# Transformer block on eight cores: 3 instead of 12 weight-cast pieces are queued per step of the first LayerNorm stage

**Profiler page.** The page is one execution under the profiler, slowest core; times in us unless marked ns, Lnnn a source line. Parts: engine busy times, 40 slices in busy tenths (PEclk is TensorE's granted clock), DMA queues, the critical chain, the costliest instruction groups (busy, mean ns, idle before and its releaser), DMA issues.

```text
span 5098.9 us, 53687 instructions; the slowest of 8 cores (5058.7 to 5098.9 us)
## 1 busy us (share of the span) xinstructions
PE 3764.7 (74%) x15040; PEld 1492.6 (29%) x15040; DVE 1969.8 (39%) x3364; ACT 1605.4 (31%) x2501; POOL 182.7 (4%) x341
## 2 busy tenths in 40 slices
PE   3300067999689898889892467999789988888883
PEld 3300031122134333333331332122133333333331
DVE  1210002477333352452544131466533254452554
ACT  3300022466233232331321432466423132241330
POOL 1111111100000000000000000000000000000000
PEclk9999986599799999999995568589889999999997
DMA  5544555420132434243332102000123333333332
GB/s 117 100 84 85 90 95 100 84 40 1 50 132 108 156 146 154 111 153 137 139 122 74 42 17 50 1 1 1 50 100 132 137 135 120 150 149 141 149 112 83
DMA packets 97347, 490.26 MB, mean 96 GB/s; under 512 B 12000, under 2 KB 12032, under 8 KB 55088
## 3 DMA queue, kind: packets, MB, share of 16 engines
q1 hardware_dynamic: 59680, 385.93, 20.4%
q0 software_dynamic: 37392, 100.89, 11.3%
HBM read 486.81 MB, written 58.72 MB: 107 GB/s over the span
## 4 chain that ended last, share of the span: by engine, by line
PE 60%; DMA 25%; issue 6%; DVE 5%; ACT 3%; SPq 0%; POOL 0%; DVEq 0%; ACTq 0%; POOLq 0%
PE ps L945 27%; DMA castslot<-w 12%; DMA w1r<-scrW 9%; PE ps L1009 8%; PE psOT L577 7%; PE psS L669 6%; PE psBC L600 3%; PE psOT L630 3%; PE psC L512 1%; PE psC L464 1%; PE psA_r L361 1%; DMA rowsl<-rows 1%; PE psA_tr L341 1%; PE ps L893 1%; DMA arena<-x 1%
## 5 line engine op out<-in xcount | busy, mean ns | idle before, releaser
L945 PE MATMUL ps<-xnT,w1r 128*128 128x512 bf16 x8192 | 1845.4, 385 | 237.9 <-DMA w1r<-scrW 188.4
L945 PEld LDWEIGHTS ps<-xnT,w1r 128*128 128x128 bf16 x8192 | 794.3, 99 | 1286.2 <-issue 395.0
L954 ACT ACTIVATE gbuf<-ps,b_sb 128x512 bf16<-128x512 f32 x1024 | 701.3, 687 | 1359.7 <-PE ps L945 1097.3
L678 ACT ACTIVATE etb<-psS 128x1024 bf16<-128x1024 f32 x512 | 522.8, 1023 | 424.9 <-PE psS L669 406.9
L1009 PE MATMUL ps<-wor,interT 128*128 128x512 bf16 x2048 | 443.7, 379 | 8.4 <-ACT gbuf L954 7.9
L963 DVE TENSOR_TENSOR sel<-gbuf,mbc 128x512 bf16<-128x512 bf16 x256 | 108.9, 425 | 834.8 <-ACT gbuf L954 834.8
L464 PE MATMUL psC<-xnT,wslot 128*128 128x512 bf16 x512 | 115.6, 390 | 425.0 <-DMA wslot<-qwT 425.0
L577 PE MATMUL psOT<-etb,v 128*65 128x512 bf16 x1024 | 375.9, 455 | 0.0
L669 PE MATMUL psS<-qT,kT 64*128 64x512 bf16 x1024 | 366.1, 444 | 4.3 <-ACT etb L678 2.3
L341 PE MATMUL psA_tr<-eye_f,arena 128*128 128x128 f32 x256 | 98.0, 445 | 329.3 <-DVE arena L326 293.3
L590 DVE RECIPROCAL arena<-psOT 1x512 f32<-1x512 f32 x64 | 214.5, 3352 | 218.5 <-PE psOT L577 217.6
(11 more groups left out here) (104 smaller groups left out, 2739.1 us busy)
## 6 DMA issues: line engine op xcount, KB each, us to landing
w1r<-scrW SPq DMA_DIRECT2D x256, 1024.0 KB, 7.5
wor<-scrWo SPq DMA_DIRECT2D x64, 1024.0 KB, 5.7
castslot<-w POOLq DMA_DIRECT2D x128, 256.0 KB, 5.1
scrW<-castslot POOLq DMA_DIRECT2D x128, 256.0 KB, 3.3
arena<-x SPq DMA_DIRECT2D x16, 1024.0 KB, 7.0
arena<-x SPq DMA_DIRECT2D x32, 512.0 KB, 5.5
out<-arena SPq DMA_DIRECT2D x32, 512.0 KB, 2.9
castslot<-wo POOLq DMA_DIRECT2D x32, 256.0 KB, 5.2
```

Of the source, the lines that this page charges most:

```text
L678: E.emit("scalar", lambda s, par_=spar, pair_=pair, eo=eoff: s.activation(etb_t[:, eo + pair_ * 1024:eo + (pair_ + 1) * 1024], ps_s[par_][ ...
L945: t_.matmul(ps8[:, gp_ * 512:(gp_ + 1) * 512], w1r[:, sl_, cc_ * 512 + ic_ * 128:cc_ * 512 + (ic_ + 1) * 128], xnT[:, cc_, 8 + tb_ * 512:8 ...
L954: E.emit("scalar", lambda s, e_=e, icg_=icg, gp_=gpar: s.activation(gbuf[:, icg_ % 2, e_, :], ps8[:, gp_ * 512:(gp_ + 1) * 512], AF.Gelu, ...
```

**Timings so far.**

- time, median of 3 runs: 5321.3 us (5107.57 to 5758.89)
- profiled execution: time / span of its slowest core: 5100.45 us / 5098.9 us
- TensorE matmul busy: 3764.7 us, 74% of the span
- VectorE / ScalarE busy: 1969.8 us (39%) / 1605.4 us (31%)
- GpSimd busy: 182.7 us (4%)
- mean DMA rate: 96 GB/s
- chain that ended last, by engine: PE 60%, DMA 25%, issue 6%, DVE 5%, ACT 3%
- largest groups of that chain: PE matmul L945 27%, DMA castslot<-w 12%, DMA w1r<-scrW 9%

**Reference program.**

```python
xn = _layernorm(x)                       # x: (16, 2048, 1024) float32
# attention, 16 heads of 64; keys and values from a stride-2 depthwise convolution
q  = xn @ q_w.T + q_b
xd = conv3_stride2(xn) + conv_b          # 1024 rows for 2048
k  = xd @ k_w.T + k_b ; v = xd @ v_w.T + v_b
att = softmax(q k^T / 8) v
attn = att @ out_w.T + out_b
# FFN: four experts' W1 (1024 x 4096), one chosen per token, one shared Wo
expert = argmax(xn @ W_router)
h  = gelu(einsum('th,ehi->tei', xn, W1) + b1)[expert]
y  = layernorm(h @ Wo + bo + xn) * gamma + beta
out = x + attn + y
```

**Modification.** In the loop over the 8 steps of stage A of sequence 0, each step now emits 3 pieces of the cast where it emitted 12: 24 pieces in stage A where there were 96. The three calls of 10 pieces behind the loads of Q's, K's and V's weights stay, and so does the call that emits all pieces left behind the load of the output projection's weight: 34 before, 106 now. Nothing else differs.

```diff
             m_masks_prev = sV.n
             m_tr_done = sT.n
             if b == 0:
-                drain_cast(12)
+                drain_cast(3)
```

**Predicted.** The prediction took GpSimd's queue, not TensorE, to bound stage C's start in sequence 0. Stage B would start at about 1135 instead of 1331 us, netting 196 us: 5100 - 196 = 4904 us; it predicted 4910 us, range 4850 to 5060 us.

**Outcome.** The edit saved 3.9% of the run time.

The change makes the kernel faster: 4906.34 us median of 8 runs, lowest 4893.19 us. Some runs of both kernels had the cores of one die or both at a lower clock and took longer; they count in this median and in that of 5321.3 us before, and are left out of all that follows. The six runs of the 8 that are left took 4893.19 to 4909.56 us, those of the kernel before 5087.29 to 5107.57 us; the ratio is 0.9611, 95% interval 0.9591 to 0.9631. The profiled execution took 4909.19 us, against 5100.45 us before; the spans are 4907.7 us and 5098.9 us, 191.2 us apart.

What follows compares the result with a forecast made beforehand.

Steps and rivals of the forecast that it cites:

- forecast 391: Start of stage C, sequence 0: Q's weight load issued about 235 us, Q starting near 250 us, 391 us earlier.
- the attention ends at 940 us: Sequence 0: the attention, which ended at 1331 us before the change, would end at 940 us.
- the casts near 1132 us: Behind the output weight's load, issued at 460 us: 15 + 106 x 6.2 = 672 us, ending near 1132 us.
- idle some 190 us: Ahead of stage B: attention done, some 190 us waiting for casts; stage B starts about 1135 instead of 1331 us.
- The strongest way to no gain: Beside the attention: 106 pieces at 8.1 us instead of 6.2 would leave stage B's start unchanged, time 5105 us.
- the forecast's own terms: GpSimd's queue in sequence 0: output weight's load issued at 460 us, then 15 us plus 106 pieces at 6.2 us each.
- The pieces ahead of Q's weight: GpSimd's queue in stage A: 24 pieces at 6.4 us from about 9 us, reaching the barrier at about 163 us.
- the steps between the weight loads: Stage C, sequence 0: steps of 74, 77 and 74 us should stay, so the output weight's load is issued at 460 us.
- stage A ended 3 us later than said: Sequence 0: stage A's end, when Q's weight load is issued, was put at about 235 us.
- a small loss from TensorE's granted clock: Sequence 0, after the new idle stretch ahead of stage B: a small loss may come from the clock; no size given.

**Why the prediction was right.**

The forecast was 4910 us (4850 to 5060), and the kernel took 4906.34 us. The reasons held, step by step; that the figure is only 4 us off is in part luck, as the last points show.

- **Main cause: a matrix load stood behind work that had no hurry, in one queue that runs in order.** GpSimd issues both the 160 cast pieces of the FFN's weights (each a load, a wait and a store) and the loads of the attention's weights. With 96 pieces ahead of it the load of Q's weight was issued at 626.0 us though stage A, the first LayerNorm, had ended at about 234 us, and TensorE stood idle for 407.6 us. With 24 pieces it is issued at 238.0 us and Q starts at 255.4 us instead of 641.3: 386 us earlier, forecast 391. Of "DMA: Bandwidth & Descriptors" in the Trainium skill, the section "SWDGE vs HWDGE vs iDMA" gives casting in a DMA to GpSimd alone; every cast here is indeed issued there, and no run tried another engine.
- **The gain isn't kept whole: the queue is a second limit.** The work isn't removed, and the barrier ahead of stage B, the FFN, waits for the last stored piece. Forecast: the attention ends at 940 us, the casts near 1132 us, idle some 190 us. Measured: 944 us, 1144.4 us for the last store's issue, 205 us. So of the 386 us 184 are left at the first FFN matmul (1391.2 to 1207.3 us) and 191 in the span. With the barrier's wait for the casts taken away, and the cast buffer kept to the end, the first FFN matmul came at 1044.4 us and the kernel took 4770.51 to 4796.06 us. So 163 us of the idle time were the barrier's; without it some 40 us were left in which the FFN's first loads waited for their own pieces.
- **Beside the attention a piece costs what was forecast.** The strongest way to no gain was that a piece beside the attention takes 8.1 us and not 6.2 (by the forecast's own terms, 475 + 106 x 8.1 us, that makes 5103 us, not the 5105 it gives). From the store at 489.5 us to the one at 1144.4 us, 105 pieces took 6.24 us each, 6.3 beside the attention and 6.1 in the idle stretch behind it. The attention lost nothing either, 483 us against 484.
- **What was off.** The pieces ahead of Q's weight were priced at 6.4 us, a mean over 96 of which two thirds ran in the idle stretch. Beside stage A the 24 took 7.1 us each with the first load's wait, as the first 24 had in the kernel before, so the queue was free at 180 us and not at 163. It cost nothing, since stage A lasted to 238 us. The last store came at 1144.4 us for 1132: the steps between the weight loads were 76.5, 77.2 and 77.5 us instead of 74, 77 and 74, stage A ended 3 us later than said, and the rest is 0.04 us a piece. But this is the latest core, and the others issue that store at 1112.2 to 1136.5 us; the forecast lies inside the spread of the cores. The FFN of sequence 0 gave back 6 of the 12 us: from its first matmul to the next sequence's load of Q's weight it ran 2811.1 - 1207.3 = 1604 us, against 3000.9 - 1391.2 = 1610 us before. That was not forecast.
- **How much is cast in stage A sets the time, as long as the queue is not late for Q.** With 3 pieces a step GpSimd waits 58.1 us for stage A's end. With 4 that is 11.7 us and the kernel takes 4841.41 to 4849.56 us; with none it is 231.7 us and the kernel takes 5038.74 to 5042.07 us, only 1% under the kernel before on the same chip (5086.15 and 5087.87). In all three Q starts between 254.3 and 255.4 us. So an early Q gives next to nothing by itself: each piece that isn't cast in stage A comes back ahead of the FFN, as 5 to 8 us (128 us for 24 pieces, 63 us for 8). The idle time of the queue doesn't come back one for one: without the 24 pieces it waits 174 us more, and the last store is 128 us later.
- **Where the moved pieces go matters as much.** With the 72 pieces moved only to the place between the loads of Q's and K's weights, Q was equally early, but TensorE waited 458.3 us for K's weight and the kernel took 5139.63 to 5155.67 us, slower than before. Behind the output projection's weight they have the whole attention to hide in, as no later weight is loaded by that queue in sequence 0.
- **The clock.** The prediction named a small loss from TensorE's granted clock after the new idle stretch. The stretch and the 58 us behind it did show 0.51 and 0.50 (the 1.2 GHz level), but the 60 us from the attention's end to the first FFN matmul had shown 0.54 before the change as well, and over the 1140 us or so behind that the clock is 0.97 in both. The loss is about a microsecond at most: in the first 5 us of the FFN TensorE starts 13 matmuls where it had started 16.

**What to carry to other kernels.**

When background work shares an in-order queue with loads on the critical path, count two ends: when the urgent load gets its turn, and when the background work must be finished. Put at least as much ahead of the urgent load as fits before it is needed; less only lets the queue idle and shifts the wait to the later end. Whether more does harm depends on the other end: with 4 pieces a step the attention ended at 943 us and the last store was issued at 1081.2 us, so Q could have come some 130 us later at no cost (an estimate from these two times). Between 4 and 12 pieces a step nothing was run, and with 4 only 11.7 us of idle queue were left to gain. Sum the queue by its cost per piece (6.2 to 7.1 us here, ahead of the FFN) and compare its end with that of the work that it hides behind: the gain is what the later of the two leaves.

**What the runs showed of the hardware.**

- The mean granted clock fell while the kernel got faster: 0.888 to 0.864 on the two profiled cores. The 407 idle us before had counted at 1.00 and the 205 idle us after count at 0.51. A mean clock over the span also weighs stretches without a matmul, so it isn't to be read as the speed of the matmuls.
- The 1.00 in the first stretches is no level that the matmuls ran at. In the kernel before, the transposes of stage A (L341) take 448 ns at the median in sequence 0, where the column says 1.00, and 448 ns in sequence 1, where it says 0.50; and right behind the 407 idle us at 1.00 the first matmuls of Q take 631 ns, where they take 379 ns from 650 us on, and where the first of the FFN, behind the stretch at 0.50, take 631 ns too. So the durations show the 1.2 GHz level from the start of the span, and a clock column is to be checked against the duration of one kind of matmul.
- The cost of a cast piece depends on what runs beside it. From store to store it was 6.9 us beside stage A, 6.2 us in the idle stretch behind it (kernel before, 234.7 to 625.4 us), 6.3 us beside the attention with the change, and 8.0 us beside the FFN, for the last 16 pieces of the kernel whose barrier doesn't wait. There they also slowed the FFN's own weight loads (46 us more waiting for W1), and the last store was issued at 1167.8 us and not at 1144.4.
- Cores with the same program start stage B at different times when the casts set it: with the change, the first FFN matmul came at 1207.3 us on core 1 and at 1182.4 us on core 4, with spans of 4907.7 and 4879.2 us. Before, when the attention set it, core 4 was the later (1391.2 us, core 1 1379.4). Over all eight cores that first matmul came within 33 us with the change (1174.9 to 1207.3 us) and within 19 us before (1372.4 to 1391.2 us).
